# Folding and routing the expert layer by quarters on centred tokens

## What was changed

The 16 blocks are reordered into four quarters (2 heads, both sides). Squares, statistics, fold, constants, similarities and the first tile's routing run by quarters, interleaved on each engine, and the first two groups of tile 0 are worked between them. `mix` subtracts the mean from the covariance itself and leaves the negated mean, which ScalarE adds as it copies the turned tokens, so that the statistics need no pass for the mean and the shift is only beta. The covariance (upper triangle) gets its own buffer. The weights of quarters 0 and 1 are staged late in `mix` in what was attention output, those of quarters 2 and 3 at the start of `experts`. Every later tile is routed by quarters as well, two steps each. The core of the diff:

```diff
-            pe.matmul(tp[0][:], ones[:], sums, start=True, stop=True).then_inc(mean_full, 1)
+            pe.matmul(tp[0][:], ones[:], sums, start=True, stop=True)
+            for a in range(DC):
+                last = pe.matmul(tp[1][:, a:a + 1], sums[:, a * P:(a + 1) * P], ones[:, 0:1], start=True, stop=True)
+            last.then_inc(mean_full, 1)
...
-            act.wait_ge(cov_done, NT)
-            act.activation(cov[:, 0, P:D], cp[0][:, P:D], ACT.Copy, scale=2.0)
-            for a in (0, 3):
-                act.activation(cov[:, a, a * P:(a + 1) * P], cp[a][:, a * P:(a + 1) * P], ACT.Copy)
+            act.wait_ge(mean_full, 1)
+            act.activation(mean_x, tp[0][:], ACT.Copy).then_inc(mean_made, 1)
+            for a in range(DC):
+                act.wait_ge(cov_made, a + 1)
+                act.activation(tri[a][:, 0:P], tri[a][:, 0:P], ACT.Copy, scale=0.5)
...
+            vec.wait_ge(mean_full, 1)
+            chain.link(vec.tensor_scalar(mean_n[:], tp[1][:, 0:DC], -float(B * TQ), None, ALU.mult))
+            vec.tensor_scalar(mean_neg[:], tp[1][:, 0:DC], -1.0, None, ALU.mult)
+            vec.wait_ge(mean_made, 1)
             vec.wait_ge(cov_done, NT)
-            for a in (1, 2):
-                vec.tensor_scalar(cov[:, a, (a + 1) * P:D], cp[a][:, (a + 1) * P:D], 2.0, None, ALU.mult)
-                vec.tensor_copy(cov[:, a, a * P:(a + 1) * P], cp[a][:, a * P:(a + 1) * P])
-            vec.wait_ge(mean_full, 1)
-            vec.tensor_copy(mean_x, tp[0][:])
+            for a in range(DC):
+                vec.scalar_tensor_tensor(out=tri[a], in0=mean_x[:, a * P:D], scalar=mean_n[:, a:a + 1],
+                                         in1=cp[a][:, a * P:D], op0=ALU.mult, op1=ALU.add).then_inc(cov_made, 1)
...
-        NORM_AT, COPY_AT, WEIGHTS_AT = 0, 3, 6
-        SIM_AT = {0: (1, 1, 1), 3: (2, 0, 0), 5: (2, 0, 1), 7: (2, 1, 0)}
-        TURN_AT = 2
+        FIRST = 2
+        FIRST_SIM = {2: (1, 1), 3: (1, 2), 4: (1, 3), 5: (2, 0), 6: (2, 1), 7: (2, 2)}
+        FIRST_PARTS = {4: (0, 1), 5: (2, 3), 6: (4, 5), 7: (6, 7)}
+        SIM_AT = {0: (1, 3), 2: (2, 0), 4: (2, 1), 6: (2, 2)}
+        NORM_AT, WEIGHTS_AT = 0, 6
+        def turn_at(t):
+            return 4 if t == 0 else 1
...
+            sp.dma_start(keys[NQ - 1], keys_t[:, (NQ - 1) * QK:QC, :]).then_inc(last_staged, 16)
+            for s in range(2):
+                sp.dma_start(w_key[:, 2 + s, :, :], f_wq.rearrange("(a p) e -> p a e", p=P)[:, :, (2 + s) * D:(3 + s) * D]
+                             ).then_inc(late_staged[s], 16)
+            for k in range(QK):
+                sp.dma_start(turned[NQ - 1][k], f_wqt[:, (NQ - 1) * QK + k, :]).then_inc(last_staged, 16)
...
                     if t == 0 and g == 2:
-                        shift_keys(1)
-                        pool.wait_ge(w_full, 2 * PH)
+                        pool.wait_ge(w_full, 2 * DC)
                         gate(pool, passed)
-                    if g % HH == 0:
-                        pool.wait_ge(routed, t * 2 + g // HH + 1)
+                    if t == 0 and g == 3:
+                        pool.wait_ge(w_full, 3 * DC)
+                        gate(pool, passed)
+                        pool.wait_ge(const_made, NQ)
+                        gate(pool, passed)
+                    if g % QH == 0:
+                        pool.wait_ge(routed, t * NQ + g // QH + 1)
...
-            def squares(half, k):
-                n = half * HQC + k
-                wait_count(pe, z_read, n - 2)
+            def squares(c):
+                q, k = c // QK, c % QK
+                wait_count(pe, z_read, c - 2)
+                if q >= 2 and k == 0:
+                    pe.wait_ge(late_staged[q - 2], 16)
                 for a in range(DC):
-                    last = pe.matmul(zs[n % 3][:, a * P:D], w_nat[half][:, a, k, :], cov[:, a, a * P:D],
+                    last = pe.matmul(zs[c % 3][:, a * P:D], w_nat[q][:, a, k, :], tri[a],
                                      start=(a == 0), stop=(a == DC - 1))
                 last.then_inc(z_full, 1)
-            def fold_weights(half, side):
-                pe.wait_ge(gained, half + 1)
+            def fold_weights(q):
+                pe.wait_ge(gained, q + 1)
+                wait_count(pe, const_made, min(q, 2) + 1 if q else 0)
                 for a in range(DC):
-                    n = half * PH + side * DC + a
-                    if half == 0 and a == 0 and side == 0:
-                        pe.wait_ge(z_read, HQC)
-                    if a % 2 == 0:
-                        wait_count(pe, w_act, n // 2 - 1)
-                    else:
-                        wait_count(pe, w_dve, n // 2 - 1)
-                    for k in range(4):
-                        last = pe.matmul(ws[half][n % 4][:, k * P:(k + 1) * P],
-                                         w_turned[half][:, side * 4 + k, a * P:(a + 1) * P],
-                                         keys_gain[:, side * 4 + k, :], start=True, stop=True)
+                    wait_count(pe, w_kept, q * DC + a - 1)
+                    for k in range(QK):
+                        last = pe.matmul(fold_bank(q, a)[:, k * P:(k + 1) * P],
+                                         turned[q][k][:, a * P:(a + 1) * P], keys_gain[:, k, :], start=True, stop=True)
                     last.then_inc(w_full, 1)
...
-            for k in range(HQC):
-                squares(0, k)
-                if k == 4:
-                    pe.wait_ge(ident_here, 16)
-                    turn(0)
-            fold_weights(0, 0)
-            fold_weights(0, 1)
-            constants(0)
-            pe.wait_ge(const_made, 2)
-            pe.wait_ge(w_act, DC)
-            pe.wait_ge(w_dve, DC)
-            similar(0, 0, 0)
-            similar(0, 0, 1)
-            for k in range(HQC):
-                squares(1, k)
-            fold_weights(1, 0)
-            constants(1)
-            fold_weights(1, 1)
-            pe.wait_ge(const_made, 4)
-            pe.wait_ge(w_act, 2 * DC)
-            pe.wait_ge(w_dve, 2 * DC)
-            similar(0, 1, 0)
-            similar(0, 1, 1)
+            squares(0)
+            squares(1)
+            pe.wait_ge(ident_here, 16)
+            turn(0)
+            squares(2)
+            squares(3)
+            for q in range(3):
+                constants(q)
+            squares(4)
+            fold_weights(0)
+            similar(0, 0)
+            squares(5)
+            squares(6)
+            squares(7)
+            constants(3)
+            squares(8)
+            fold_weights(1)
+            similar(0, 1)
+            squares(9)
+            squares(10)
+            squares(11)
+            squares(12)
+            fold_weights(2)
+            similar(0, 2)
+            group(0, 0, 0)
+            squares(13)
+            squares(14)
+            squares(15)
+            fold_weights(3)
+            similar(0, 3)
+            group(0, 0, 1)
             turn(1)
-            similar(1, 0, 0)
-            similar(1, 0, 1)
+            similar(1, 0)
...
-                act.activation(xt[:], tp[:], ACT.Copy).then_inc(xt_made, 1)
-            def spread(half):
-                act.wait_ge(var_made, half + 1)
+                wait_count(act, sim_made, NQ * t)
+                for d in range(DC):
+                    last = act.activation(xt[:, d * P:(d + 1) * P], tp[:, d * P:(d + 1) * P], ACT.Identity,
+                                          bias=mean_neg[:, d:d + 1])
+                last.then_inc(xt_made, 1)
...
-            def statistics(half, chain):
-                for k in range(HQC):
-                    if k >= 2:
-                        vec.wait_ge(dve, chain.base + chain.n - 1)
-                    chain.mark(vec.tensor_tensor_reduce(junk[k % 2], w_turned[half][:, k, :], mean_x, 1.0, 0.0,
-                                                        ALU.mult, ALU.add, mean_q[:, k:k + 1]))
-                    n = half * HQC + k
-                    vec.wait_ge(z_full, n + 1)
-                    vec.tensor_tensor_reduce(zs[n % 3], zs[n % 3], w_turned[half][:, k, :], 1.0, 0.0,
-                                             ALU.mult, ALU.add, square[:, k:k + 1]).then_inc(z_read, 1)
-                chain.settle()
-                vec.wait_ge(z_read, (half + 1) * HQC)
-                chain.link(vec.tensor_tensor(var[:], mean_q[:], mean_q[:], ALU.mult))
-                chain.link(vec.scalar_tensor_tensor(out=var[:], in0=square[:], scalar=1.0 / (B * TQ), in1=var[:],
-                                                    op0=ALU.mult, op1=ALU.subtract))
-                vec.tensor_scalar(var[:], var[:], 0.0, None, ALU.max).then_inc(var_made, 1)
...
+            def statistics(c):
+                q, k = c // QK, c % QK
+                if k == 0:
+                    wait_count(vec, var_made, q)
+                if c == (NQ - 1) * QK:
+                    vec.wait_ge(last_staged, 16 * (QK + 1))
+                vec.wait_ge(z_full, c + 1)
```

(251 more changed lines are left out.)

208 lines of the change are left out of this document (99 added, 109 removed).

## The program it belongs to

```python
x = x + cross_attention(layernorm(x), ctx)      # B=2, 1024 tokens, D=512, 16 heads
# expert layer on n = layernorm(x):
q = n @ w_q                                     # 2 sides x 8 heads x 128 columns = 16 blocks
q = (q - mean(q)) * rsqrt(var(q) + eps) * gamma + beta      # mean, var over all 2048 tokens
sim = q . keys                                  # per head and side, 128 keys
sx, ix = top_k(sim[0], 8);  sy, iy = top_k(sim[1], 8)
scores, pk = top_k(sx[:, None] + sy[None, :], 8)            # 8 experts per token and head
h = softmax(scores) * gelu(n . down_embed[indices])
x = x + sum(h * up_embed[indices])              # 64 experts of 2 x 512 floats per token
```

## Baseline

| what | value |
|---|---|
| time, median of 3 runs | 2686.14 us (2685.13 to 2686.48) |
| the profiled execution | 2690.29 us, span 2688.1 us |
| PE, DVE, POOL, ACT busy | 92%, 70%, 67%, 37% |
| mean granted clock of TensorE | 0.955 |
| gather queue (software_dynamic) | 604.05 MB, 63.8% of 16 engines' span |
| whole span | 266 GB/s |

### One profiled run, no edit

The page is one execution under the profiler, slowest core; times in us unless marked ns, Lnnn a source line. Parts: engine busy times, 40 slices in busy tenths (PEclk is TensorE's granted clock), DMA queues, the critical chain, the costliest instruction groups (busy, mean ns, idle before and its releaser), DMA issues.

```text
span 2688.1 us, 35408 instructions
## 1 busy us (share of the span) xinstructions
PE 2468.0 (92%) x11626; PEld 1339.2 (50%) x11626; DVE 1874.9 (70%) x5684; ACT 985.6 (37%) x1910; POOL 1799.9 (67%) x1475
## 2 busy tenths in 40 slices
PE   8997999999999999989788989889899898898977
PEld 6885565555555555467433334334333333343432
DVE  4333878787778787445477777777777777777774
ACT  3221456666566565622022222222222222222222
POOL 1210588888888887853357777777777777777774
PEclk9998899999999999989899999999999999999998
DMA  6554365666666665461379999999999999999996
GB/s 206 175 168 123 66 134 115 133 119 130 123 126 124 125 128 121 90 249 56 136 277 418 419 419 419 410 416 411 402 417 413 411 405 417 416 399 414 410 412 268
DMA packets 213911, 713.98 MB, mean 266 GB/s; under 512 B 26642, under 2 KB 28178, under 8 KB 210130
## 3 DMA queue, kind: packets, MB, share of 16 engines
q0 software_dynamic: 165888, 604.05, 63.8%
q1 hardware_dynamic: 47844, 107.72, 13.7%
HBM read 610.44 MB, written 34.13 MB: 240 GB/s over the span
## 4 chain that ended last, share of the span: by engine, by line
PE 17%; POOL 15%; DVE 8%; DMA 7%; issue 7%; ACT 0%; POOLq 0%; DVEq 0%
POOL ring_all L1325 15%; PE ex_acc L1400 12%; DMA ring_all<-table,ex_idx 7%; DVE ring_all L1670 3%; PE ex_sim L1387 3%; DVE ex_pick L1629 1%; DVE ex_hot L1635 0%; DVE ex_hot L1638 0%; DVE ex_sel L1640 0%; PE ex_sim L1337 0%; PE ex_sim L1384 0%; ACT ex_diag L1487 0%; PE ex_acc L1354 0%; PE ex_zp L1337 0%; PE ex_sim L1354 0%
## 5 line engine op out<-in xcount | busy, mean ns | idle before, releaser
L1325 POOL DMA_INDIRECT ring_all<-table,ex_idx x1024 | 983.3, 960 | 400.3 <-issue 333.9
L1400 PE MATMUL ex_acc<-ring_all,ex_diag 128*128 128x512 f32 x2048 | 954.9, 624 | 140.9 <-ACT ex_diag L1487 140.9
L1670 DVE CUSTOM_DVE_ANT_0 ring_all<-ring_all,ex_xn 128x512 f32<-128x512 f32 x1024 | 642.4, 690 | 284.0 <-DMA ring_all<-table,ex_idx 283.5
L1400 PEld LDWEIGHTS ex_acc<-ring_all,ex_diag 128*128 128x128 f32 x2048 | 406.7, 201 | 671.3 <-issue 621.0
L792 DVE TENSOR_REDUCE at_mpart<-at_m_ps 128x1 f32<-128x512 f32 x978 | 609.0, 682 | 157.2 <-PE at_m_ps L636 157.0
L776 ACT ACTIVATE at_pf<-at_s_ps 128x1024 f32<-128x1024 f32 x512 | 496.7, 1022 | 375.2 <-PE at_s_ps L664 375.2
L608 POOL TENSOR_TENSOR at_pc<-at_pf 128x1024 f32<-128x1024 f32 x192 | 484.5, 2577 | 42.2 <-ACT at_pf L776 42.2
L1487 ACT ACTIVATE ex_diag<-ex_ident,ex_coef 128x128 f32<-128x128 f32 x1024 | 313.1, 388 | 299.4 <-DVE ex_coef L1691 294.7
L636 PE MATMUL at_m_ps<-at_ka,at_qa 100*128 100x512 f32 x978 | 379.0, 429 | 1.5 <-DVE at_mpart L797 1.5
L664 PE MATMUL at_s_ps<-at_qa,at_ka 102*128 102x512 f32 x1024 | 323.4, 399 | 0.0
L685 PE MATMUL at_o_ps<-at_pf,at_vs 128*32 128x256 f32 x4096 | 268.9, 386 | 0.1
(11 more groups left out here) (185 smaller groups left out, 2060.4 us busy)
## 6 DMA issues: line engine op xcount, KB each, us to landing
at_many<-at_pc POOLq DMA_DIRECT2D x128, 512.0 KB, 4.6
at_ka<-ka_d SPq DMA_DIRECT2D x96, 256.0 KB
ring_all<-table,ex_idx POOLq DMA_INDIRECT x1024, 6.3
at_qa<-qa_d SPq DMA_DIRECT2D x96, 128.0 KB
ao<-ctx_t SPq DMA_DIRECT2D x8, 1024.0 KB, 8.2
ka_d<-pj_hi SPq DMA_DIRECT2D x32, 256.0 KB, 3.0
ka_d<-pj_lo SPq DMA_DIRECT2D x32, 256.0 KB, 3.5
ao<-x SPq DMA_DIRECT2D x4, 1024.0 KB, 6.8
```

Of the source, the lines that this page charges most:

```text
L1325: pool.indirect_dma_start(ring[g % RG][:, k, :], None, table, bass.IndirectOffsetOnAxis(ap=idx[t % 2][:, n:n + 1], axis=0),).then_inc(rows ...
L1400: last = pe.matmul(acc[u][:], diag[g % 2][k][:], ring[g % RG][:, k, D:EW], start=(g == 0 and k == 0), stop=(g == PH - 1 and k == TOPK - 1))
L1670: chain.mark(vec.tensor_tensor_reduce(down, down, xn[t % NB][:], 1.0, 0.0, ALU.mult, ALU.add, hid[g % 2][:, k:k + 1]))
```

## Measured

Faster: a run takes 1.0% less time than it did.

The changed kernel takes 2657.19 us (median of 4 runs, 2656.79 to 2658.52), the kernel before 2686.31 us in the same comparison. The ratio is 0.9895, with a 95% interval of 0.9882 to 0.9907: 29 us, or 1.05%, faster.

The account below looks back on a forecast made before the run. From 1400 us the gathers' rate bounds the kernel. A first gather 25 us earlier leaves about 16 us after tile 0's VectorE work, and mixing may give back 1 us: 2671 us, range 2654 to 2684.

Parts of the forecast that it names:

- That only the start of the stream can pay: Gather stream: from 1400 us the kernel runs at the gathers' rate, bytes unchanged, so only an earlier start gains.
- The first gather at 1282 us: Start of the gather stream: quarters let the first gather start at about 1282 us instead of 1307.3, some 25 us earlier.
- the 1 us reckoned: End of the mixing stage: taking the mean out there may give back 1 us of the gain.
- That VectorE would take back 9 of the 25 us: Tile 0 on VectorE: its work ends at about 1430 us, gather 96 at about 1446, leaving about 16 us of 25.
- 8 us of VectorE per group: Tile 0 on VectorE: a group's dots take 6.2 us, with the gelu steps about 8.
- The two other terms: Tile 0 on VectorE: a quarter's routing takes about 7 us; statistics, affines and waits add some 60 us.
- Who paces the first tile: Tile 0: it becomes VectorE's, with about 120 us of routing and groups plus some 60.
- Slower by VectorE reaching the gathers' pace in every tile: Every tile: quarter routing costs 1.5 us per tile, the start's gain halves, about 2702 us; chance of slower 0.07.

Follow-up runs that it names:

- rebuilt two-batch kernel: Changed kernel with groups 0 and 1 after the fold, two batches, constants between fold and similarities, and 16 mean passes put back: 2677.76 us, ratio 0.997.

## Looking back

### Why the prediction was right on the time, and where its reasoning missed

**The time.** Forecast were 2671 us with a range of 2654 to 2684 and 0.83 for faster; measured were 2657.2 us against 2686.3. The direction and the range held, but the gain is 29 us where about 15 were forecast, and it did not come by the path that was forecast: that the range holds is in part luck, since terms missed on both sides.

**The main cause.** The groups of the first tile are worked off earlier, because TensorE and VectorE idle less between the covariance and the first tile: from 1240 to 1360 us they are busy for 103.1 and 68.8 us, against 94.4 and 60.6 before. The dots of group 0 start at 1305.6 us instead of 1358.0, those of group 2 at 1349.3 instead of 1373.0, and gather 96 is 29.3 us earlier, of which 28.4 are left at the last gather. The largest single part is the working of groups 0 and 1 between the quarters: with both groups put behind the last routing, and nothing else altered, the kernel took 2668.8 us, 11.6 us more. A second part lies in the fold's chain. With two batches instead of four quarters on top, 2670.1 us; with the constants again between fold and similarities, 2676.3 us; with the mean passes as well, 2677.8 us. These steps add up to 20.6 of the 29 us. In the changed kernel itself the mean passes alone cost 4.8 us (2662.0 us). The last 8 us to the kernel before were not isolated, and their cause stays open. The traces show four candidates: the fold's wait for the affine of a whole half (3.6 us behind the last squares in either half of before, against 2.0 us in the middle of the fold in the rebuilt two-batch kernel), a bank of similarities that took 6.35 us instead of 3.65, a routing that starts behind two banks instead of one, and GpSimd's scaling of the second half's keys, which comes behind 16 gathers at 1329.1 us before and by 1320.3 in the rebuilt kernel.

**That only the start of the stream can pay: right about the place, wrong about the event.** The later tiles stayed at the gathers' pace as forecast: 412 GB/s at a DMA share of 1.02, and 992.4 us from tile 4 to the last gather against 991.7 before. But the forecast put the gain into the first gather. With that gather held until 1289.9 us the kernel took 2656.7 us, no more than without. What sets the end is when a ring buffer is emptied for gathers 32 and on, and that follows from dots and group sums, not from the first arrival. The sum of group 0 ends at 1375.1 us before, and gather 32 starts at 1375.9; the sums of groups 1 and 2 end at 1347.0 and 1365.8 us after, and gathers 40 and 48 start at 1347.8 and 1366.7.

**The first gather at 1282 us: placed well, partly by luck.** It came at 1282.8 us. The forecast took 25 us off from 4 blocks of squares less (8.6 us), half of the fold, one bank less and a shorter routing, terms that come to about 21. The traces split the 24.5 us otherwise: the fold starts only 3.6 us earlier, from its start to the first similarities are 10.3 us less, the banks take 7.1 us less, and from there to the gather are 3.5 us less. In the second of these are 5.7 us of constants between fold and similarities (1279.77 to 1285.48 us in the kernel before), and in the third 2.7 us of a bank at the lower clock; the forecast named neither. The squares gave less because the end of the mixing stage cost more than the 1 us reckoned: TensorE stood idle for 3.2 us ahead of the first squares instead of 1.0, and the first two blocks took 4.61 + 2.78 us instead of 2.16 each, some 5 us in all.

**That VectorE would take back 9 of the 25 us: the term that was mis-sized.** The forecast reckoned 8 us of VectorE per group, from 8 x (0.69 + 0.08) us of dots, and put the end of tile 0 on VectorE at 1430 us and gather 96 at 1446. In the trace the dots of tile 1 start at 1412.4 us and gather 96 at 1432.6. The pieces of a group follow each other every 0.61 us (view of the chain, after):

```profile
1349.34 0.60 DVE ring_all L1724
1349.95 0.61 DVE ring_all L1724
```

A group without routing takes 5.8 us on VectorE (dots at 1349.3, 1355.1 and 1360.9 us), not 8; over 8 groups that is 18 us, more than the 13 us by which gather 96 came earlier than forecast. The kernel before already showed the shorter spacing: 454.4 us of busy time for 724 dots is 0.63 us each, while its mean of 690 ns counts the overlap of neighbours twice. The Trainium skill says, in Perfetto Trace Analysis, Optimizing Scalar/DVE Operations, that an instruction's data-access overhead, about 60 ns for VectorE on SBUF, shows about doubled in the profile, since its write-acknowledgement half overlaps with the next instruction. The trace agrees in kind and about in size: the dots show 0.69 us at a spacing of 0.61, an overlap of 0.08. The two other terms missed in opposite directions: a quarter's routing takes about 6 us and not 7 (dots 11.8 us apart with one, 5.8 without), 8 us less over two tiles, and what is left for statistics, affines and waits, taken from 1250 us to 1412.4, is by that estimate 68 us and not 60.

**Who paces the first tile.** The forecast named VectorE. For groups 4 to 7 VectorE has little to spare (dots of groups 4, 5 and 6 at 1360.9, 1372.7 and 1384.5 us, 11.8 us apart with one quarter's routing each), but TensorE runs without a gap from 1366 to 1467.9 us, at 6.87 + 0.43 + 3.63 = 10.93 us per group, since the change puts one bank of similarities behind each group there. At 10.93 against the 10 us of the gathers, part of the lead is given back: 32.9 us at the first gather of tile 1 (1421.4 us before, 1388.5 after), 27.7 at that of tile 2 (1502.2 and 1474.5). These are the spacings of one trace; no run took these banks of similarities away.

**Slower by VectorE reaching the gathers' pace in every tile: did not happen.** Its busy time rose by 21.5 us over 940, or 1.9 us per tile of 82.6, from 76% to 79%.

### What to carry to other kernels

Before crediting an earlier start of a stream, ask whether somebody is waiting for its first pieces: here the first gathers had at least 7 us of slack, and what counted was when the ring's buffers were emptied. Work that is ready, such as the first groups, is best slotted between the pieces of a preparation that keeps the same engine waiting, which was worth 11.6 us, where cutting the preparation from two batches into four, with those groups behind it, gave 1.4. Take off such a preparation's chain what need not stand there: putting the constants back between fold and similarities cost 6.2 us. Count the events of two traces from a common start, since two executions can differ by 3 us before the edit acts. For the cost of a run of like instructions divide the busy time by the count, not take the mean duration.

### What the runs showed of the hardware

The granted clock of TensorE made visible differences in this start-up. Views of stretches, first of before and then of after (us; busy PE, PEld, DVE, ACT, POOL; clock; DMA share; GB/s):

```profile
1280.00:1286.00 6.00, 2.28 (x5) 0.58 (x3) 2.71 (x5) 1.19 (x2) 0.00 (x0) 0.91 0.01 3
1286.00:1293.00 7.00, 7.00 (x11) 2.70 (x10) 0.00 (x0) 0.00 (x0) 0.00 (x0) 0.59 0.00 0
```

```profile
1250.20:1254.80 4.60, 4.58 (x9) 2.79 (x10) 1.61 (x8) 0.81 (x1) 0.51 (x3) 0.50 0.63 147
```

```profile
1355.00:1366.00 11.00, 10.25 (x17) 4.23 (x17) 10.62 (x38) 5.81 (x18) 2.22 (x3) 0.69 0.64 239
```

After 6 us in which TensorE was busy for 2.28, waiting for the constants, the mean granted clock was 0.59, that is mostly the lower level of 1.2 GHz, and the bank took 6.35 us; the next took 3.65. In the kernel after, the first 8 matmuls of the squares, behind 3.2 us without a matmul, took 4.61 us at a clock of 0.50, the lower level throughout. The group sum that follows the wait for the dots of group 2 (idle for 1.3 and 2.9 us, a bank between) took 10.09 us instead of 6.87. The Trainium skill, in TensorE: Matmul & The Clock Gate, Part 1, says that the array falls to 1.2 GHz after it has idled; these three stretches agree.

Not every such wait had this price. The last group sum stands behind an idle time of 2.96 us in the execution before and 2.98 us in the one after:

```profile
2674.86 10.13 PE ex_acc L1400 x16
```

```profile
2646.47 7.12 PE ex_acc L1448 x16
```

The granted clock was 0.70 in the first of these sums and 1.00 in the second. So a wait of about 3 us cost 3 us more than its own length in one execution and next to nothing in another, and single traces differ by that much at their end.
